# Routing and experts of a feed-forward layer: two blocks or one, and the layout of the output weights

## The edit

The programs of both phases become plain functions, and feed_forward opens one block in which each engine runs the first and then the second. The second phase's SyncE, TensorE and ScalarE wait for a new semaphore, planned, which VectorE raises when the plan of tiles is written; TensorE also waits until the shared expert's last result has left PSUM. One PSUM tensor serves both. Both phases' SBUF tensors and semaphores now live until the end of the feed-forward. w2 is stored as [P, 2, E, D] in place of [P, E, 2, D], and keep.expert holds the expert's number times D.

```diff
--- before.py
+++ after.py
@@ -499,7 +500,7 @@
     def sb(name, shape, dt=F32):
         return ctx.enter_context(nc.sbuf_tensor(name, shape, dt))
 
-    keep.w2 = sb("w2", [P, E, 2, D])
+    keep.w2 = sb("w2", [P, 2, E, D])
     keep.sw1, keep.sw3 = sb("sw1", [P, SF]), sb("sw3", [P, SF])
     keep.sbias = sb("sbias", [P, 2, 3])
     keep.sw2 = sb("sw2", [P, 3, D])
@@ -542,9 +543,9 @@
                     (w13[e, :, HIDDEN + i], dram[bias][e, 0:P]),
                     (w13[e, lo:lo + FH, HIDDEN + 2 + i], dram[bias][e, P:F])]
         out += [
-                (keep.w2[:, e, 0, :], dram["w2"][e, 0:P, :].rearrange("e f d -> f e d")),
-                (keep.w2[LOW:LOW + FH, e, 1, :], dram["w2"][e, P:F, :].rearrange("e f d -> f e d")),
-                (keep.w2[LOW + FH:LOW + FH + 1, e, 1, :], dram["b2"][e].unsqueeze(0))]
+                (keep.w2[:, 0, e, :], dram["w2"][e, 0:P, :].rearrange("e f d -> f e d")),
+                (keep.w2[LOW:LOW + FH, 1, e, :], dram["w2"][e, P:F, :].rearrange("e f d -> f e d")),
+                (keep.w2[LOW + FH:LOW + FH + 1, 1, e, :], dram["b2"][e].unsqueeze(0))]
 
     out += [(slots[IDLE:SLOTS].rearrange("(a b) c -> a (b c)", a=P), dram["slot_rows"][E * P:].rearrange("(a b) c -> a (b c)", a=P))]
     return out
@@ -732,7 +733,7 @@
 
     @block.gpsimd
     def _(pool):
-        nc.gpsimd.memset(keep.w2[:, :, 1, :], 0.0).then_inc(s["w2_zero"], 1)
+        nc.gpsimd.memset(keep.w2[:, 1, :, :], 0.0).then_inc(s["w2_zero"], 1)
         pool.wait_ge(s["w2_zero"], 1)
 
         nc.gpsimd.memset(maskneg[:, :], 0.0).then_inc(s["mx_chain"], 1)
@@ -1083,10 +1084,19 @@
         act.copy(self.outT[:, b * T:(b + 1) * T], bank[:, :]).then_inc(self.s["xnT"], 1)
 
 
+@dataclass
+class EngineParts:
+    sync: object
+    gpsimd: object
+    tensor: object
+    scalar: object
+    vector: object
+
+
 PACE = 5
 
 
-def route_and_share(nc, ctx, dram, keep, tag, slots_dram):
+def route_and_share(nc, ctx, dram, keep, tag, slots_dram, ps):
 
 
 
@@ -1118,11 +1128,9 @@
     first_f = sb("first_f", [P, SLOT_TILES])
     sil = sb("sil", [P, 2, 3, HALFQ])
     up = sb("up", [P, 2, 3, HALFQ])
-    ps = ctx.enter_context(nc.psum_tensor(tag + "ps", [P, 8, 512], F32))
     ps_gate, ps_before, ps_sum = (ps[:, 7, i * NT * E:(i + 1) * NT * E] for i in range(3))
     norm = Norm(nc, ctx, keep, tag, keep.rows[:, 0], keep.xnT, [HT] + [0] * (B - 1))
-    s = semaphores(nc, ctx, tag + "route", "gate less exp either counts counted slots rows ends padded scattered hidden sil up out added chain")
-    block = ctx.enter_context(nc.Block())
+    s = semaphores(nc, ctx, tag + "route", "gate less exp either counts counted slots rows ends padded scattered hidden sil up out added planned chain")
 
     def split(x):
         return x.rearrange("p (t e) -> p t e", e=E)
@@ -1135,14 +1143,12 @@
             engine.dma_start(slots_dram.rearrange("n c -> (n c)")[bass.ds(at, P * ROW)],
                              dram["slot_rows"][e * P:(e + 1) * P, :].rearrange("n c -> (n c)")).then_inc(s["padded"], 16)
 
-    @block.sync
-    def _(sp):
+    def sync(sp):
         pad(sp, [e for e in range(E) if e % 4])
         sp.wait_ge(s["padded"], 16 * E)
         sp.wait_ge(s["scattered"], 16 * TOPK * TILES)
 
-    @block.gpsimd
-    def _(pool):
+    def gpsimd(pool):
         for b in range(B):
             pool.wait_ge(s["slots"], b + 1)
             pool.wait_ge(s["rows"], b + 1)
@@ -1151,8 +1157,7 @@
                     nc.gpsimd.indirect_dma_start(out=slots_dram, out_offset=bass.IndirectOffsetOnAxis(ap=keep.slot[:, k, t:t + 1], axis=0),
                                                  in_=keep.rows[:, k, t, :], in_offset=None).then_inc(s["scattered"], 16)
 
-    @block.tensor
-    def _(pe):
+    def tensor(pe):
         def turn(b):
             norm.wait_xn(pe, b)
             for h in (2 * b, 2 * b + 1):
@@ -1221,8 +1226,7 @@
             chunk(n)
         shared_down(QUADS - 1)
 
-    @block.scalar
-    def _(act):
+    def scalar(act):
         def take(b):
 
             for h in (2 * b, 2 * b + 1):
@@ -1263,8 +1267,7 @@
         for n in range(PACE * B, 3 * QUADS):
             silu(n)
 
-    @block.vector
-    def _(dve):
+    def vector(dve):
         link = chained(dve, s["chain"])
         v = nc.vector
 
@@ -1374,10 +1377,12 @@
                 link(v.tensor_scalar(expert_f[:, :], expert_f[:, :], float(E - 1), None, ALU.min))
                 v.tensor_copy(keep.plan[:, :, 0:2], first_f[:, :].rearrange("p (m i) -> p m i", i=2))
                 v.tensor_scalar(keep.plan[:, :, 2:4], expert_f[:, :].rearrange("p (m i) -> p m i", i=2), float(P), None, ALU.mult)
-                v.tensor_copy(keep.expert[:, :], expert_f[:, :])
+                v.tensor_scalar(keep.expert[:, :], expert_f[:, :], float(D), None, ALU.mult).then_inc(s["planned"], 1)
         for n in range(PACE * B + 2, 3 * QUADS):
             chunk(n)
         shared_add(QUADS - 1)
+
+    return EngineParts(sync, gpsimd, tensor, scalar, vector), s["planned"], s["added"]
 
 
 XS_RING = 12
@@ -1387,7 +1392,7 @@
 Y_RING = 4
 
 
-def experts(nc, ctx, dram, keep, tag, slots_dram, parted_dram, out):
+def experts(nc, ctx, dram, keep, tag, slots_dram, parted_dram, out, ps, planned, added):
 
 
     def sb(name, shape, dt=F32):
@@ -1409,10 +1413,9 @@
     back_in = [s[f"back{b}"] for b in range(B)]
     N = SLOT_TILES
     stats = Stats(nc, ctx, keep, tag) if out is None else None
-    block = ctx.enter_context(nc.Block())
-
-    @block.sync
-    def _(sp):
+
+    def sync(sp):
+        sp.wait_ge(planned, 1)
         def store(b):
             if out is not None:
                 sp.dma_start(out[b].rearrange("(t p) d -> p t d", p=P), keep.x[:, b * NT:(b + 1) * NT, :]).then_inc(keep.stored, 16)
@@ -1455,11 +1457,12 @@
             pool.wait_ge(back_in[b], 16)
             nc.gpsimd.tensor_tensor(back[:, b, :, 0:D], back[:, b, :, 0:D], back[:, b, :, D:2 * D], ALU.add).then_inc(s["summed"], 1)
 
-    @block.tensor
-    def _(pe):
+    def tensor(pe):
+        pe.wait_ge(planned, 1)
+        pe.wait_ge(added, B * T // HALFQ)
 
         which = {}
-        w2 = keep.w2[:, :, :, :].rearrange("p e c d -> p (e c d)")
+        w2 = keep.w2[:, :, :, :].rearrange("p c e d -> p c (e d)")
         pe.wait_ge(s["ready"], 1)
         for i in range(N + 3):
             if i < N:
@@ -1478,7 +1481,7 @@
                 nc.tensor.matmul(h[:, 0, :], w[:, 0:P], xsT[:, j % 2, :], start=True, stop=True).then_inc(s["h"], 1)
                 nc.tensor.matmul(h[0:LOW + FH, 2, :], w[:, 2 * P:HIDDEN], xsT[:, j % 2, :], start=True, stop=True).then_inc(s["h"], 1)
                 nc.tensor.matmul(h[:, 1, :], w[:, P:2 * P], xsT[:, j % 2, :], start=True, stop=True).then_inc(s["h"], 1)
-                which[j] = nc.tensor.value_load(keep.expert[0:1, j:j + 1], min_val=0, max_val=E - 1)
+                which[j] = nc.tensor.value_load(keep.expert[0:1, j:j + 1], min_val=0, max_val=(E - 1) * D)
             if 3 <= i:
                 j = i - 3
                 e = which.pop(j)
@@ -1486,12 +1489,12 @@
                 if j >= 1:
                     pe.wait_ge(s["y"], j)
                 for c in range(2):
-                    mm = nc.tensor.matmul(ps[:, 1, 0:D], aT[:, j % A_RING, c, :], w2[:, bass.ds(e * (2 * D) + c * D, D)],
+                    mm = nc.tensor.matmul(ps[:, 1, 0:D], aT[:, j % A_RING, c, :], w2[:, c, bass.ds(e, D)],
                                           start=(c == 0), stop=(c == 1))
                 mm.then_inc(s["y_ps"], 1)
 
-    @block.scalar
-    def _(act):
+    def scalar(act):
+        act.wait_ge(planned, 1)
         def fetch(n):
             row = nc.scalar.value_load(keep.plan[0:1, n // 2, 3:4], min_val=0, max_val=(E - 1) * P)
             if n >= W_RING:
@@ -1563,6 +1565,8 @@
         if out is None:
             stats.vector_rstd(v, B - 1)
 
+    return EngineParts(sync, gpsimd, tensor, scalar, vector)
+
 
 def feed_forward(nc, ctx, dram, keep, tag, slots_dram, parted_dram, out=None):
     def sb(name, shape, dt=F32):
@@ -1574,9 +1578,35 @@
     keep.expert = sb("expert", [P, SLOT_TILES], I32)
     keep.plan = sb("plan", [P, SLOT_TILES // 2, 4], I32)
     with ExitStack() as c:
-        route_and_share(nc, c, dram, keep, tag + "r_", slots_dram)
-    with ExitStack() as c:
-        experts(nc, c, dram, keep, tag + "e_", slots_dram, parted_dram, out)
+        ps = c.enter_context(nc.psum_tensor(tag + "ps", [P, 8, 512], F32))
+        first, planned, added = route_and_share(nc, c, dram, keep, tag + "r_", slots_dram, ps)
+        then = experts(nc, c, dram, keep, tag + "e_", slots_dram, parted_dram, out, ps, planned, added)
+        block = c.enter_context(nc.Block())
+
+        @block.sync
+        def _(sp):
+            first.sync(sp)
+            then.sync(sp)
+
+        @block.gpsimd
+        def _(pool):
+            first.gpsimd(pool)
+            then.gpsimd(pool)
+
+        @block.tensor
+        def _(pe):
+            first.tensor(pe)
+            then.tensor(pe)
+
```

(10 more changed lines are left out.)

## The computation

```python
x = x + attn_a(layernorm(x), ...)
x = x + ffn(layernorm(x), ...)
x = x + attn_b(layernorm(x), ...)
x = x + ffn(layernorm(x), ...)

def ffn(x, gate_w, gate_b, w1, b1, w3, b3, w2, b2, sw1, sb1, sw3, sb3, sw2, sb2):
    logits = xf @ gate_w + gate_b                     # 4096 tokens, 16 experts
    scores = softmax(logits)
    top_vals, top_idx = top_k(scores, 2)
    cw = (one_hot(top_idx, 16) * top_vals[..., None]).sum(axis=1)
    h = einsum('td,edh->teh', xf, w1) + b1            # 128 -> 176
    g = einsum('td,edh->teh', xf, w3) + b3
    y = einsum('teh,ehd,te->td', silu(h) * g, w2, cw) + cw @ b2
    z = silu(xf @ sw1 + sb1) * (xf @ sw3 + sb3) @ sw2 + sb2   # shared, 352 wide
    return y + z
```

## Where the time went without the edit

| | |
|---|---|
| median of the timed runs | 1264.51 us |
| the profiled execution: its time, its span | 1267.3 us, 1265.5 us |
| TensorE busy, share of the span | 1036.2 us, 82% |
| VectorE, ScalarE, GpSimd busy | 880.9, 642.9, 451.2 us |
| granted TensorE clock, mean | 0.882 |
| last scatter of the first routing issued; first load of its experts' rows | 780.56; 789.05 us |
| last scatter of the second routing issued; first load of its experts' rows | 1110.86; 1119.34 us |
| expert loops, first to last matmul with w2 | 797.9 to 907.9 us; 1128.1 to 1237.5 us |
| idle time of TensorE that the waits show from 1140 to 1230 us | 0.2 us |

### Its profile

How to read it: one execution, slowest core, us unless ns; L and a number is a source line. 1 busy time by engine, 2 the same in 40 slices (tenths; PEclk the granted TensorE clock), 3 DMA queues, 4 the chain that set the end, 5 groups by cost and what they waited for, 6 DMA issues and landing times. The chain is left out here.

```text
span 1265.5 us, 23231 instructions
## 1 busy us (share of the span) xinstructions
PE 1036.2 (82%) x7000; PEld 625.6 (49%) x7000; DVE 880.9 (70%) x2535; ACT 642.9 (51%) x1301; POOL 451.2 (36%) x556
## 2 busy tenths in 40 slices
PE   4766489999999999999887983999637599749990
PEld 3544234444444444444245652899623356449990
DVE  4899588888888888888326663677563756637772
ACT  5654126666666666666645630666430165136660
POOL 1154211111222222222200775566530037736664
PEclk9676559999999999999987997999856789969996
DMA  2013342322223223331000122888520001358876
GB/s 81 13 54 96 99 66 39 56 47 42 41 59 62 49 46 82 63 66 31 18 3 1 47 65 70 227 229 233 174 82 1 0 24 54 82 149 232 238 206 210
DMA packets 118627, 108.80 MB, mean 86 GB/s; under 512 B 32118, under 2 KB 104103, under 8 KB 118475
## 3 DMA queue, kind: packets, MB, share of 16 engines
q1 hardware_dynamic: 97514, 72.52, 25.0%
q0 software_dynamic: 9216, 19.02, 4.3%
q10 hardware_dynamic: 11776, 15.78, 4.3%
HBM read 79.40 MB, written 33.64 MB: 89 GB/s over the span
## 5 line engine op out<-in xcount | busy, mean ns | idle before, releaser
L906 DVE TENSOR_REDUCE b_mx<-b_ps_sm 128x1 f32<-128x512 f32 (+3 forms) x768 | 379.8, 550 | 64.1 <-PE b_ps_sm L822 36.3
L785 ACT ACTIVATE b_probs<-b_ps_sm 128x1024 f32<-128x1024 f32 (+3 forms) x384 | 290.8, 808 | 196.5 <-PE b_ps_sm L860 195.9
L838 PE MATMUL b_ps_o<-b_probs,v 128*9 128x512 f32 (+3 forms) x1536 | 161.4, 493 | 0.5 <-POOL b_probs L766 0.3
L766 POOL TENSOR_SCALAR_AFFINE_SELECT b_probs<-b_probs 128x512 f32<-128x512 f32 x128 | 81.4, 636 | 202.4 <-ACT b_probs L785 202.4
L818 PE MATMUL b_ps_sm<-b_k_stack,b_q_stack 72*128 72x512 bf16 (+1 forms) x480 | 143.9, 340 | 1.2
L822 PE MATMUL b_ps_sm<-b_maskneg,b_ident_b 128*128 128x128 bf16 x512 | 114.7, 229 | 0.0
L860 PE MATMUL b_ps_sm<-b_q_stack,b_k_stack 75*128 75x512 bf16 (+1 forms) x480 | 110.6, 327 | 0.0
L1151 POOL DMA_INDIRECT slots<-f2rows,f2slot x64 | 63.2, 988 | 120.1 <-DVE f2slot L1341 100.9
L818 PEld LDWEIGHTS b_ps_sm<-b_k_stack,b_q_stack 72*128 72x128 bf16 x480 | 45.6, 100 | 107.5 <-DVE b_mx L906 69.7
L818 PE MATMUL b_ps_sm<-k_stack,q_stack 72*128 72x512 bf16 (+3 forms) x288 | 89.7, 361 | 10.8 <-POOL b_maskneg L740 9.8
L1452 POOL DMA_INDIRECT parted<-f1e_y,f1e_xs x80 | 76.6, 958 | 51.7 <-DVE f1e_y L1548 51.7
(11 more groups left out here) (316 smaller groups left out, 2089.9 us busy)
## 6 DMA issues: line engine op xcount, KB each, us to landing
f1e_w<-w SPq DMA_DIRECT2D x40, 186.0 KB
f1e_w<-w ACTq DMA_DIRECT2D x40, 186.0 KB
f2e_w<-w SPq DMA_DIRECT2D x40, 186.0 KB
f2e_w<-w ACTq DMA_DIRECT2D x40, 186.0 KB
b_k_stack<-k_parts SPq DMA_DIRECT2D x30, 192.0 KB
b_q_stack<-q_parts SPq DMA_DIRECT2D x90, 64.0 KB
f1e_xs<-slots SPq DMA_DIRECT2D x80, 65.0 KB
f2e_xs<-slots SPq DMA_DIRECT2D x80, 65.0 KB
```

What stands on the lines that cost most here:

```text
L766: nc.gpsimd.affine_select(out=blk, in_=blk, compare_op=ALU.is_ge, fill=0.0, base=0, pattern=[[0, G], [1, P]], channel_multiplier=-1).then_ ...
L785: nc.scalar.activation(probs[:, i % 3, 2 * hp:2 * hp + 2, 0:w], ps_s[:, hp, :, 0:w], ACT.Exp, scale=SCALE).then_inc(s["exp"], 1)
L838: mm = nc.tensor.matmul(ps_o[32 * j:32 * j + HD + 1, lo - hf * HALFQ:HALFQ], keep.v[:, b * NT + kb, g * G + j, :], probs[:, i % 3, j, 0:w] ...
L906: nc.vector.tensor_reduce(mx[:, u % 2, c // HALFQ, j * NT + qt:j * NT + qt + 1], ps_sm[:, bank_of[at], 0:keys], AX_X, ALU.max).then_inc(s[ ...
```

## Timing with the edit

Faster: a run takes 0.72% less time than it did.

Over 7 runs of each kernel, taken side by side, the changed kernel takes 1258.14 us (1253.99 to 1259.56) and the kernel before 1266.34 us (1263.09 to 1268.66). The ratio is 0.9928 with a 95% interval of 0.9916 to 0.9940, which at 1266 us is a gain of 9.1 us (7.6 to 10.6); the medians differ by 8.2 us. The profiled execution after took 1257.55 us, with a span of 1255.8 us and a mean granted clock of 0.883, against a span of 1265.5 us and 0.882 before: 9.7 us less.

A forecast was written before the change was run, and what follows sets the result against it. It took the handovers to be set by the routing block's end and the loop by TensorE, never idle. From 1264.5 us it took 7.8 for the handovers and 1 for addresses, giving 1255.7 us, range 1247 to 1259.5.

The forecast's parts named there:

- the drain's wait: End of the routing block: GpSimd's drain holds all engines to 1117.3 us though SyncE is free at 1113.3; one block removes this.
- 5.0 us earlier for the first load at each handover: Handover from routing to experts: SyncE goes on at 1113.3 us, so the first load comes at about 1114.3, not 1119.34.
- 1.1 us for each feed-forward: End of the experts: the two rounds of semaphore clearing move there from the handover, costing 1.1 us per feed-forward.
- the second charge: End of the second feed-forward's experts: the 1.1 us set against the gain for semaphore clearing moved there.
- 1 us for cheaper addresses of w2: Expert loop, matmuls with w2: multiplying the expert's number beforehand makes register operations cheaper; likeliest gain 1 us.
- one chance in four to about 8: Expert loop: one chance in four that cheaper or vanished register operations gain near 8 us, of 14.7 us if none hidden.
- The rival: Expert loop: new index adds one register operation per matmul, 14.7 us, ending at 1271.4; slower by over 0.3% has 0.03.
- 7.8: Both handovers: 5.0 us gained less 1.1 us of clearing, 3.9 us for each feed-forward, 7.8 us for both.

## Afterwards

### Why the prediction was right: the drain's wait was the term that counted

The main cause of the gain of 9.1 us is that the loads of the experts no longer wait for GpSimd's drain at the end of the routing block. Before, the second feed-forward's last scatter was issued at 1110.86 us, SyncE was ready at 1113.3, the drain ended at 1117.1 and the first load of rows was issued at 1119.34; with one block that load comes 3.4 us after the last scatter instead of 8.5. With the drain alone put back ahead of SyncE's loads, everything else as changed, the kernel took 1265.19 us, a ratio to the kernel before of 0.9992 against 0.9928 with the change: 8.1 us by the times, 5.9 between the two traces. With routing and experts in two blocks again it took 1266.96 us, ratio 1.0002.

- The prediction took 5.0 us earlier for the first load at each handover, from the 0.9 us that SyncE needs to get from its release to it. It was 5.1 us at both.
- It took those 5.0 us as the gain until the first matmul with w2. There the handovers were 5.3 and 6.2 us shorter. The excess was not in the sum: the first rows landed sooner (4.1 and 2.9 us from issue to the first transpose before, 2.2 us after), so the first transpose came 7.0 and 5.8 us earlier. At the first handover 1.7 us of that were lost again before the first matmul with w2: TensorE waited 0.7 us for the second tile's rows, and its granted clock stayed at 0.50 until 7.7 us after the first transpose, where before the change it rose to 1.00 after 4.0 us. With ScalarE's two early fetches of weights held back until the scatter had landed, the first transpose began 2.7 and 2.9 us after the issue, and the kernel took 1258.50 us, ratio 0.9945 (0.9929 to 0.9962): by the traces some 1 us of the gain is theirs, by the times it cannot be told from nothing. What else made the first landing of the first handover 4.1 us before is open.
- It said that the clearing of semaphores is moved, not removed, and charged 1.1 us for each feed-forward. In the trace 1.1 us came back behind the first feed-forward's loop and 1.9 behind the second's. At the end of the kernel the last barrier of the block is passed at 1264.8 and the span ends 0.7 us later; after the change it is 1253.4 and 2.4 us. So the second charge was too small by 0.8 us, of which 1.7 - 1.1 = 0.6 us is clearing that costs more there.
- It took 1 us for cheaper addresses of w2, and gave one chance in four to about 8. That step was wrong about whether anything changes: all 320 register operations of 46 ns are still there, and with the layout and the new index alone the kernel took 1265.77 us, ratio 0.9997 (0.9986 to 1.0009). The loops did get 0.7 and 0.5 us shorter, but in the traces of the changed kernel and its three variants with the same loop code the loops lie between 108.4 and 109.6 us, so this stands inside their scatter. The 8 us set on the one chance in four fit what the operations cost: with both matmuls of every tile reading expert 0's w2 at a fixed place, which takes the operations out, the kernel took 1247.94 us, 7.1 us less by the ratios, and the loops were 6.8 and 5.0 us shorter in the trace.
- The rival, one more register operation for each matmul and 1271.4 us, did not come: their number and length are unchanged.

The sum was 7.8 + 1 = 8.8 us against 9.1 measured (7.6 to 10.6). That it came so close is in part luck, as the errors cancel: too much for the addresses and too little for the second clearing on one side, the faster landing left out on the other. The median of 1258.1 us lies 2.4 above the predicted 1255.7 mainly because the kernel before, timed beside it, took 1266.3 us and not 1264.5.

The Trainium skill, DMA: Bandwidth & Descriptors, Two DMAs through the same engine are not ordered, says that the completion semaphore is the ordering a kernel has: once it has its full count, the data has landed. By that rule, the change loses nothing by dropping the drain: SyncE's wait on the scatters' semaphore, which both kernels have, already orders the loads behind the scatters. The trace shows the times only: the changed kernel's loads of the second feed-forward are issued at 1109.41 us, 1.2 us after SyncE's wait for that semaphore ends and, as the drain ended 5.3 us behind the last scatter's row in the other traces (here 1106.95), about 2.8 us before a drain would have ended.

### What to carry to other kernels

Where a phase ends with DMAs issued by GpSimd, look at the drain at the block's end beside the wait that really guards the next phase; here it ended 3.8 us after that wait did and so set the time of every engine. Joining phases in one block pays, in the main, what stands between the last needed event and the next phase's first load. Clearings of semaphores whose owners now live longer, and the barriers behind them, come back at the end, so subtract them. A register operation ahead of a matmul was not free in this loop, in which TensorE shows almost no wait: count the operations left after a rewrite of the index, since a simpler expression in the source may leave them all.

### What the runs showed of the hardware beyond this

GpSimd's drain behind indirect DMAs lasted well past the point where their semaphore had its full count. It ended at 1117.1 us in the kernel before, 5.3 us after the last scatter's row ends (1110.86 + 0.95) and 3.8 us after SyncE had the last scatter's semaphore. A drain written out by hand behind the last scatter ended at 788.2 us, again 5.3 us after that row's end (781.9 + 1.0). GpSimd's drains in the barriers that follow the clearing take 34 ns there. Why the drain behind the scatters goes on for so long is not shown by these runs.

With the register operations ahead of the matmuls with w2 taken out, and with them the address from a register, the kernel got shorter by between half and four fifths of the operations' own time (7.1 us by the times, 11.8 in the two loops of the trace, of 14.7 us), although each lasts only 46 ns and those matmuls are 275 ns each in the records. The waits named no reason: from 1140 to 1230 us of the kernel before they give 0.2 us of idle time for TensorE. TensorE's busy share did not show it either: 107.9 of 109.3 us in the changed kernel's first loop, and 100.3 of 102.5 with the operations taken out. Only taking them out showed that they cost time.
